# Gated cross-attention and feed-forward block: DMA transposes in place of TensorE transposes

## The diff under test

Normalised rows and probabilities stay in rows and are split there: ScalarE writes the first fp16 part, GpSimd subtracts for the second. SP then issues one DMA transpose for both parts of a tile (128 x 1024 fp16 for rows, 128 x 2048 for probabilities) from SBUF to SBUF. All TensorE transposes and the identity are gone, and so are the evictions with their splits from PSUM. The scale of the probabilities moves into the row sum. The output of the attention has two PSUM banks in place of one. The last attention product runs inside the first feed-forward batch, after chunk 1. The pieces of weights are cast in other tiles, several buffers lie elsewhere, and the first feed-forward batch is unrolled on TensorE and VectorE.

```diff
-PIECES_OF_PERIOD = ((0, 1), (), (2, 3), (4, 5))
+PIECES_OF_PERIOD = ((0, 1), (2, 3), (4, 5), ())
+LAST_ATTENTION_AT = 1
...
 SP
+            def transpose_rows(n):
+                m = n % 2
+                sp.wait_ge(x_lo_ready, n + 1)
+                if n < NT:
+                    if n >= 2:
+                        sp.wait_ge(scores_ready, n - 1)
+                    dst = xt[:, m].rearrange("p s c t -> p (s c) t")
+                else:
+                    i = n % TPB
+                    if n >= NT + TPB:
+                        sp.wait_ge(up_filled, (n - NT) // TPB * JCH)
+                    dst = x2t[:, :, :, i * P:(i + 1) * P].rearrange("p s c t -> p (s c) t")
+                sp.dma_start_transpose(dst, x_rows[m]).then_inc(xt_loaded[m], 16)
+            def transpose_probabilities(t):
+                m = t % 2
+                sp.wait_ge(p_lo_ready, t + 1)
+                if t >= 2:
+                    sp.wait_ge(attn_ready, t - 1)
+                sp.dma_start_transpose(pt[:, m].rearrange("p s q t -> p (s q) t"), p_rows[m]).then_inc(pt_loaded[m], 16)
...
+            load_batch(1)
+            transpose_rows(0)
+            transpose_rows(1)
+            load_batch(2)
+            load_batch(3)
+            load_piece(0, wait=False)
+            load_piece(1, wait=False)
+            for t in range(NT):
+                if t >= 1:
+                    transpose_probabilities(t - 1)
+                if t < NT - 2:
+                    transpose_rows(t + 2)
+                else:
+                    for i in range(2):
+                        transpose_rows(NT + 2 * (t - NT + 2) + i)
+                if t >= TPB:
+                    for r in PIECES_OF_PERIOD[t % TPB]:
+                        n = (t // TPB - 1) * PPW + r + 2
+                        if n < PIECES:
+                            load_piece(n)
+            transpose_probabilities(NT - 1)
...
+            for b in range(B - 1):
+                for i in range(3):
+                    transpose_rows(NT + (b + 1) * TPB + i)
+                store(b, 0)
+                transpose_rows(NT + (b + 1) * TPB + 3)
+                for i in range(1, TPB):
                     store(b, i)
...
 GpSimd
+            def second_part_of_rows(n, m):
+                pool.wait_ge(x_hi_ready, n + 1)
+                nc.gpsimd.tensor_tensor(x_rows[m][:, D:2 * D], xn[m], x_rows[m][:, 0:D], ALU.subtract) \
+                    .then_inc(x_lo_ready, 1)
+            def second_part_of_probabilities(i, m):
+                pool.wait_ge(p_hi_ready, i + 1)
+                nc.gpsimd.tensor_tensor(p_rows[m][:, HL:2 * HL], ex[m], p_rows[m][:, 0:HL], ALU.subtract) \
+                    .then_inc(p_lo_ready, 1)
...
 ScalarE
+            def rows(n, t, m, fresh=False):
+                if not fresh:
+                    act.wait_ge(x_lo_ready, n - 1)
+                normalise(xn[m], t).then_inc(xn_ready, 1)
+                if not fresh:
+                    act.wait_ge(xt_loaded[m], 16 * (n // 2) if isinstance(n, int) else 8 * (n - m))
+                act.wait_ge(xn_ready, n + 1)
+                nc.scalar.activation(x_rows[m][:, 0:D], xn[m], ACT.Copy).then_inc(x_hi_ready, 1)
...
+            def first_part_of_probabilities(i, m):
+                act.wait_ge(probs_ready, i + 1)
...
+                nc.scalar.activation(p_rows[m][:, 0:HL], ex[m], ACT.Copy).then_inc(p_hi_ready, 1)
+            def attention_period(i, k, scores, probs, ln_count=None, pieces=None):
+                if probs:
+                    first_part_of_probabilities(i - 1, (k + 1) % 2)
                 if scores:
...
+                    if isinstance(i, int) and i >= NT - 2:
+                        for n in (2 * i - NT + 4, 2 * i - NT + 5):
+                            rows(n, n - NT, n % 2)
+                    else:
+                        rows(i + 2, i + 2, k % 2)
+                if pieces is not None:
+                    cast_pieces(pieces, k)
...
 VectorE
+                if not isinstance(i, int) or i >= 2:
+                    dve.wait_ge(p_lo_ready, i - 1)
...
+                nc.vector.tensor_scalar(row_sum[:, m, :], row_sum[:, m, :], 1.0 / P_SCALE, None, ALU.mult) \
+                    .then_inc(row_scaled, 1)
...
 TensorE
-                        transpose_rows(xt_ps, xn[(k + 1) % 2]).then_inc(xt_filled, 1)
...
-                    for q in range(PAIRS):
-                        last = nc.tensor.transpose(pt_ps[:, q * P:(q + 1) * P],
-                                                   ex[(k + 1) % 2][:, q * P:(q + 1) * P], ident[:, :])
-                    last.then_inc(pt_filled, 1)
...
-                        transpose_batch(b + 1, x2t_ps)
+                        if len(parts) == 2 and isinstance(b, int) and b == 0 and j == LAST_ATTENTION_AT:
+                            attention_of(NT - 1, 3, B - 1)
...
-            pe.wait_ge(shifted_ready, NT)
-            transpose_batch(0, bank)
-            attention_period(NT, 0, B, False, True, True)
-            attention_period(NT + 1, 1, B, False, False, True)
...
             pe.wait_ge(big_ready, 1)
             general = pe.value_load(big[0:1, 0:1], min_val=0, max_val=1)
+            attention_of(NT - 2, 2, B - 1)
+            pe.wait_ge(shifted_ready, NT)
+            pe.wait_ge(piece_cast, PIECES)
```

More of the change, by code:

```diff
@@ L143, in gated_block @@
         xt = work[:, 7168:8192].bitcast(FP16).rearrange("p (i s c t) -> p i s c t", i=2, s=2, c=DCH)
[L144 to L146 removed]
+        sil = [work[:, i * S:(i + 1) * S] for i in range(2)]
+        hid = [work[:, 2048 + i * S:2048 + (i + 1) * S] for i in range(2)]
+        o_sb = [spare[:, i * D:(i + 1) * D] for i in range(TPB)]
         junk = g_region[:, 2 * at_end:2 * at_end + 4 * D]
@@ L150, in gated_block @@
         krt = spare[:, :].rearrange("p (q n) -> p q n", q=PAIRS)
-        xn2 = [spare[:, i * D:(i + 1) * D] for i in range(TPB)]
+        p_rows = [spare[:, m * HL:(m + 1) * HL].bitcast(FP16) for m in range(2)]
+        x_rows = [x_parts[:, m * 2 * D:(m + 1) * 2 * D] for m in range(2)]
         warm = spare[:, 0:256].bitcast(FP16)
@@ L193, in scores_ps, with out_ps @@
             return psum[:, (i % 2) * HL:(i % 2 + 1) * HL]
[L195 to L201, removed]
+        warm_ps = psum[:, 2048:2560]
+        def out_ps(t):
+            return psum[:, 3072 + (t % 2) * 512:3072 + (t % 2) * 512 + D]
         def gate_ps(j):
@@ L285, in gated_block @@
         xn_ready = sem("xn_ready")
-        xt_filled = sem("xt_filled")
-        xt_hi_ready = sem("xt_hi_ready")
-        xt_lo_ready = sem("xt_lo_ready")
+        x_hi_ready = sem("x_hi_ready")
+        x_lo_ready = sem("x_lo_ready")
+        xt_loaded = [sem(f"xt_loaded{m}") for m in range(2)]
         half_scores_ready = sem("half_scores_ready")
@@ L301, in gated_block @@
         row_sum_ready = sem("row_sum_ready")
+        row_scaled = sem("row_scaled")
         row_inv_ready = sem("row_inv_ready")
         probs_ready = sem("probs_ready")
-        pt_filled = sem("pt_filled")
-        pt_hi_ready = sem("pt_hi_ready")
-        pt_lo_ready = sem("pt_lo_ready")
+        p_hi_ready = sem("p_hi_ready")
+        p_lo_ready = sem("p_lo_ready")
+        pt_loaded = [sem(f"pt_loaded{m}") for m in range(2)]
         attn_ready = sem("attn_ready")
@@ L387, in _, with load_batch @@
                 sp.dma_start(x_tile(t), x_d[:, t, :]).then_inc(first_x_loaded[t], 16)
-            for g in range(1, B):
+            def load_batch(g):
                 sp.wait_ge(g_filled, 4 * g + 4)
                 sp.dma_start(x_res[:, TPB * g:TPB * g + TPB], x_d[:, TPB * g:TPB * g + TPB]).then_inc(x_loaded[g], 16)
-            def load_piece(m, r, wait=True):
+            def transpose_rows(n):
[11 more added lines that the diff above has]
+                sp.dma_start_transpose(dst, x_rows[m]).then_inc(xt_loaded[m], 16)
@@ L465, in _ @@
                                         .to_broadcast([P, H // 2, L]), ALU.mult).then_inc(ready, 1)
+            second_part_of_probabilities(0, 0)
             for k in range(1, TPB):
+                second_part_of_rows(k + 2, k % 2)
                 probabilities(k, k % 2)
-            with pool.Fori(1, B) as g:
+            with pool.Fori(1, B - 1) as g:
                 for k in range(TPB):
+                    second_part_of_rows(g * TPB + k + 2, k % 2)
                     probabilities(g * TPB + k, k % 2)
-            pool.wait_ge(tensor_max, 6)
-            nc.gpsimd.partition_all_reduce(all_max[:, 4:8], tens_max[:, 4:8], P, RMAX).then_inc(max_shared, 1)
+            for k in range(TPB):
+                t = (B - 1) * TPB + k
+                for n in ((t + 2,) if k < 2 else (NT + 2 * k - 4, NT + 2 * k - 3)):
+                    second_part_of_rows(n, n % 2)
+                if k == TPB - 1:
+                    pool.wait_ge(tensor_max, 6)
+                    nc.gpsimd.partition_all_reduce(all_max[:, 4:8], tens_max[:, 4:8], P, RMAX).then_inc(max_shared, 1)
+                probabilities(t, k % 2)
```

(121 more changed lines are left out.)

251 lines of the change are left out of this document (91 added, 160 removed).

## The computation

```python
def xattn(hidden_q, kv_c, ...):            # H=16 heads, 64 context rows, D=512
    q_hk  = (hidden_q @ Wq.T).reshape(b, s, H, K)
    q_big = einsum('bshk,hkq->bshq', q_hk, w_kc_q)
    kv_rope = kv_c * cos + rotate_half(kv_c) * sin
    q_r = einsum('bshq,hqr->bhsr', q_big, W_qr)
    k_r = einsum('bld,hdr->bhlr', kv_rope, W_kr)
    attn = softmax(einsum('bhsr,bhlr->bhsl', q_r, k_r), axis=-1)
    ctx_c = einsum('bhsl,bld->bhsd', attn, kv_rope)
    return einsum('bhsd,hkd->bshk', ctx_c, w_kc_kv).reshape(b, s, H * K) @ Wo.T

def ffn(x, ...):                           # integer weights less 128, times a scale; 1408 hidden
    return qlinear(silu(qlinear(x, wq_gate, s_gate)) * qlinear(x, wq_up, s_up), wq_down, s_down)

x = x + tanh(g_xattn[0]) * xattn(layernorm(x), ctx_512, ...)   # x: 4 x 512 x 512, fp32
x = x + tanh(g_ffn[0]) * ffn(layernorm(x), ...)
```

## Where the time went without the edit

| | |
|---|---|
| median of 3 runs | 521.92 us (521.57 to 523.49) |
| the profiled execution's own time | 522.95 us |
| its span | 521.2 us |
| PE busy | 507.0 us (97%), 2550 matmuls |
| DVE busy | 322.4 us (62%) |
| ACT busy | 212.6 us (41%) |
| POOL busy | 32.8 us (6%), 28 instructions |
| granted TensorE clock | 9 (tenths) in nearly all of 40 slices |
| DMA | 32.62 MB |
| scores' maximum on DVE, exponential on ACT, one tile | 1220 ns, 1148 ns |

### One profiled run, no edit

One profiled execution on the slowest core, in us unless ns is written; L12 is line 12 of the kernel. 1 busy time (PEld: TensorE's weight loads), 2 busy tenths in 40 slices (PEclk: granted clock), 3 DMA queues, 4 the chain that ended last, 5 costly groups with the idle time before them and its releaser, 6 DMA issues.

```text
span 521.2 us, 6878 instructions
## 1 busy us (share of the span) xinstructions
PE 507.0 (97%) x2550; PEld 262.1 (50%) x2550; DVE 322.4 (62%) x530; ACT 212.6 (41%) x269; POOL 32.8 (6%) x28
## 2 busy tenths in 40 slices
PE   8979999999999999999997999999999999999997
PEld 5624487545555555555562445444454445444444
DVE  1766899897699888988887444334453334334433
ACT  3577967432425442643461345114430444013410
POOL 0000000112111111211110000000000000000000
PEclk9999999999999999999998999999999999999999
DMA  8992032400021320122100000110001000110001
GB/s 267 420 388 101 23 130 91 162 1 0 2 80 29 114 78 2 60 80 82 27 33 3 1 1 1 40 40 0 0 5 56 20 0 0 40 42 0 1 20 62
DMA packets 10246, 32.62 MB, mean 63 GB/s; under 512 B 1904, under 2 KB 2416, under 8 KB 8816
## 3 DMA queue, kind: packets, MB, share of 16 engines
q1 hardware_dynamic: 9936, 32.16, 17.0%
q10 hardware_dynamic: 288, 0.16, 0.1%
HBM read 28.13 MB, written 4.19 MB: 62 GB/s over the span
## 4 chain that ended last, share of the span: by engine, by line
PE 82%; DVE 7%; ACT 4%; DMA 3%; issue 2%; SPq 1%; POOL 0%; DVEq 0%; ACTq 0%
PE psum L1283 30%; PE psum L1255 16%; PE psum L1304 15%; PE psum L1233 14%; DVE g_region L855 3%; DMA v_region<-in_wo 3%; PE psum L1245 3%; PE psum L1175 3%; ACT g_region L510 2%; PE psum L1131 1%; DVE v_region L743 1%; PE psum L1225 1%; ACT v_region L532 1%; PE psum L1107 1%; DVE x_stats L837 0%
## 5 line engine op out<-in xcount | busy, mean ns | idle before, releaser
L1283 PE MATMUL psum<-work,g_region 128*128 128x512 f16 x704 | 154.3, 382 | 2.1 <-issue 2.1
L1283 PEld LDWEIGHTS psum<-work,g_region 128*128 128x128 f16 x704 | 69.2, 98 | 86.7 <-issue 4.8
L1255 PE MATMUL psum<-v_region,work 128*128 (+1 forms) x384 | 85.5, 379 | 0.9 <-DVE x_res L930 0.9
L1233 PE MATMUL psum<-g_region,work 128*128 (+1 forms) x360 | 80.1, 379 | 0.0
L1304 PE MATMUL psum<-g_region,v_region 128*128 128x512 f16 (+1 forms) x374 | 76.7, 366 | 0.0
L1043 DVE SCALAR_TENSOR_TENSOR work<-psum,su,work 128x512 f32<-128x512 f32 x44 | 33.0, 751 | 59.8 <-PE psum L1283 59.8
L650 ACT ACTIVATE v_region<-work 128x512 f16<-128x512 f32 x44 | 27.7, 630 | 77.8 <-DVE work L1043 77.8
L1255 PEld LDWEIGHTS psum<-v_region,work 128*128 128x128 f16 x384 | 37.5, 98 | 43.1 <-issue 1.4
L647 ACT ACTIVATE work<-psum,sg 128x512 f32<-128x512 f32 x44 | 30.0, 681 | 66.0 <-PE psum L1283 66.0
L1304 PEld LDWEIGHTS psum<-g_region,v_region 128*128 128x128 f16 x374 | 36.6, 98 | 39.0
L1233 PEld LDWEIGHTS psum<-g_region,work 128*128 128x128 f16 x360 | 35.2, 98 | 39.1
(11 more groups left out here) (118 smaller groups left out, 461.0 us busy)
## 6 DMA issues: line engine op xcount, KB each, us to landing
work<-in_wffn SPq DMA_DIRECT2D x15, 512.0 KB, 3.7
x_res<-in_wq SPq DMA_DIRECT2D x4, 1024.0 KB, 16.1
out<-work SPq DMA_DIRECT2D x15, 256.0 KB, 2.0
g_region<-in_wkcq SPq DMA_DIRECT2D x4, 768.0 KB, 15.9
v_region<-in_wo SPq DMA_DIRECT2D x3, 1024.0 KB, 15.5
x_res<-in_x SPq DMA_DIRECT2D x3, 1024.0 KB, 4.7
g_region<-in_wqr SPq DMA_DIRECT2D x4, 384.0 KB, 14.4
g_region<-in_wkckv SPq DMA_DIRECT2D x1, 1024.0 KB, 7.4
```

The source lines that it names most:

```text
L1233: last = nc.tensor.matmul(scores_ps(k)[:, n * 512:(n + 1) * 512], xt[:, m, sx, c, :], g_at(sy, c, b, n), start=c == 0 and sx + sy == 0, st ...
L1255: last = nc.tensor.matmul(out_ps, pt[:, k % 2, sx, q, :], v_at(q, sy, bb), start=q == 0 and sx + sy == 0, stop=q == PAIRS - 1 and sx == 1)
L1283: done = nc.tensor.matmul(ps, columns(w, m, c * HID + j * P, P), x2t[:, sx, c, :], start=c == 0 and (sx, w) == parts[0], stop=c == DCH - 1 ...
```

## A guess before measuring

TensorE was taken to bound the kernel (507.0 of 521.2 us busy); gains of about 30 us from removed transposes and filled idle time, less about 10 us of waits, left 20 us: 503 us, range 492 to 520 us.

## On the chip

The kernel now needs 2.5% more time.

The changed kernel takes 535.24 us (median of 4 runs, 533.98 to 535.93) against 521.77 us before (median of 4 runs): ratio 1.0248, 95% interval 1.0218 to 1.0278. It is slower, where the prediction had 503 us and a gain.

The account below looks back on a forecast made before the run.

Parts of the forecast that it names:

- so it fits: Attention: scores' end to turned probabilities takes about 16 us, against four products, 20.7 us, in steady state.
- 3 to 6 us: Middle batches: VectorE, with piece maxima and statistics in the same tiles, holds TensorE up by 3 to 6 us.
- about 10 us of losses: Whole kernel: about 10 us of the roughly 30 us gain is not kept, leaving 20 us.
- the idle 2.15 us at this seam: Attention to feed-forward: moving the last attention product into the feed-forward stage fills most of TensorE's 2.15 us idle time.
- The removed TensorE work: Transposes leave TensorE: 1.31 us per attention tile, 21 us over 16; 7.6 us in row transposes at seam and batch boundaries.
- The estimate of 2.5 to 5 us for the larger transfer: Attention: the 0.5 MB transfer of a tile's probabilities takes 2.5 to 5 us; a plain 1 MB load took 4.7 us.
- the rival of 550 us: Attention: transposing transfers take 14 us per tile, the queue sets the pace, 550 us; chance of slower by over 0.5%: 0.14.
- The wait of some 5 us for the first tile's probabilities: First tile: its attention follows only two products, 10.4 us, so TensorE should wait some 5 us.

## Looking back

### Why the prediction was wrong

**The main cause: the casts of the feed-forward weight pieces had moved ahead of the exponential on ScalarE.** The prediction gave 503 us; the kernel took 535.2 us, against 521.8 us before. With the casts alone put back behind the exponential the changed kernel took 518.3 us, 0.9905 of the kernel before (0.9868 to 0.9942). In the timeline ScalarE begins the exponential of a tile only behind the casts that stand ahead of it, and these waited for their loads, 30.5 us in all (1.2 us with the casts put back); in one tile the shifted scores were ready at 145.71, the second cast began at 148.36 and the exponential at 149.42 (with the casts put back it began 0.04 us after the shift). What comes behind it on VectorE, the row sum, the residual and the maximum of the next piece, is late by as much, and the next load waits for that maximum, so the lateness is passed on until TensorE waits for the probabilities: 7.1, 8.9 and 5.9 us at three tiles. With the casts put back these were 3.5, 3.3 and 1.9 us.

**Step that failed: "so it fits".** The prediction added durations from the end of the scores to the turned probabilities, about 16 us, and set them against four products, 20.7 us. The durations were about right: GpSimd's subtraction 2.13 us (put at 1.9), the cast 1.06 us, the transfer 4.7 us (put at 2.5 to 5), and at ten of the sixteen tiles TensorE did not wait for the probabilities. In the tile ahead of the 7.1 us wait the steps themselves took 15.9 us, but from the end of the scores to the use of the turned probabilities 27.8 us went by (141.74 to 169.57). What the sum lacked was what stands in the same engines' programs between its steps: 1.5 us until VectorE began with the scores, 3.7 us of casts ahead of the exponential, 6.4 us until SP was past the piece load. The diff has the casts in their new place and the prediction did not speak of it. Its term for all of this, "3 to 6 us" for VectorE in the middle batches, measured 16.2 us of waits there, with 5.9 us more in the last batch. Altogether TensorE waited 36 us from its first scores on, and slower matmuls behind the waits cost 9 us more; the prediction had about 10 us of losses in all.

**A second step that was missing: the flag at the seam.** The diff put GpSimd's all-reduce of the weight maxima between two tiles' work. At this seam between attention and feed-forward, TensorE needs a flag made from these maxima before it goes on. The all-reduce began 5.98 us after GpSimd was free, TensorE waited 10.05 us, and the last probabilities waited too. With a copy in place of the all-reduce the kernel took 528.3 us, 6.9 us less. In the kernel before, the same all-reduce came when GpSimd had been idle for 9 us, and it began 0.14 us after its input. The prediction had the idle 2.15 us at this seam filled; instead it grew to 10.05 us.

**A third: TensorE was slower after long waits.** Five products behind waits of 2.2 to 10 us cost 8.9 us more than their 5.34 us each. The granted clock of the stage was 0.91 against 1.00 before. Not every such wait did this: with a copy in place of the all-reduce, the product behind a wait of 2.8 us took 5.35 us. The prediction priced a wait at its own length.

**What was right.** The removed TensorE work: an undisturbed tile takes 10.36 us, not 11.67 us, which is 21 us over 16 tiles, and a feed-forward batch takes 56.98 us, not 58.73 us. The estimate of 2.5 to 5 us for the larger transfer held too (4.7 us), and with it the judgement that the queue would not set the pace: the rival of 550 us had transfers of 14 us per tile, they took 3.1 and 4.7 us from issue to landing, and with plain copies in their place the kernel took 537.1 us, no less. The wait of some 5 us for the first tile's probabilities did not come; there TensorE waited 2.2 us, for the third tile's rows. Nor is it quite so that TensorE never waited in the attention stage before: it did twice, 0.8 and 0.9 us. The Trainium skill, in "Advanced Engine Details and Errata", section "X-Bar Transpose (TRN2)", says that transposing DMAs are as fast as regular ones. The traces agree for the rows by the median, 3.1 us transposed against 2.9 us plain, but not for the probabilities, 4.7 against 3.7 us; the quickest landings were 3.0 against 2.3 us and 4.3 against 2.9 us.

**The first theory after the result was wrong as well.** Finished probabilities lay 6.4 us before SP handed them to the queue, because a piece load stood ahead in SP's program. That is plain in the timeline, but taking the hold away gained next to nothing: with loads whose data nobody waited for, the kernel took 517.2 us with SP held and 516.8 us with SP free. What the hold costs while the casts still wait for data was not run. With the pieces only moved to the tiles of before, and the casts still ahead of the exponential, it took 532.7 us.

**What stays open.** Without the misplaced casts the kernel is still some 15 us above the forecast. The seam's 6.9 us belong there by their size, but the two edits were not run together. What is left, waits of 3.5, 3.3 and 1.9 us with slower matmuls behind them, no run took away, but the traces point at VectorE. In the tile of the normalisation SP hands over the finished probabilities 6.4 us late because VectorE has not yet taken a piece's maximum; with SP freed of that, TensorE waits 2.8 us one tile later, because VectorE begins with that tile's scores 8.3 us after they are finished. The prediction had 3 to 6 us for VectorE in the middle batches; with the casts put back TensorE waited 6.7 us there.

### What to carry to other kernels

When a diff reorders an engine's program, write down for every step of the critical chain what now stands ahead of it and what that waits for; here two casts of 1.15 us that waited for loads did more harm ahead of a softmax step than a new transfer of 4.7 us behind it. A chain that fits by the sum of its durations fits only if nothing in front of its steps can wait. The longest visible hold in a timeline need not be the cause: free it alone before believing it. Here it was 6.4 us long and only decided in which tile the wait fell.

### What the runs showed of the hardware

In the changed kernel GpSimd began a partition all-reduce 5.98 us after its last subtraction, with its inputs there for longer, and the next multiply (7.62 us idle) began 5.4 us after its own input was ready. In the other five runs that keep the all-reduce it began 5.8 to 6.2 us after the subtraction; a copy in its place began without delay. In the kernel before, after 8.97 us of idling, the same all-reduce started 0.14 us after its input:

```profile
276.88 0.39 POOL L473 PARTITION_ALL_REDUCE all_max<-tens_max  x1 [8.97 <-DVE tens_max L1003]
```

Small VectorE instructions stretched while GpSimd worked. The product of the two scale vectors took 0.14 us before and 2.04 us here (timeline of the changed kernel):

```profile
276.68 2.13 POOL L496 TENSOR_TENSOR spare<-work,spare 128x1024 f16<-128x1024 f32 x1 [1.17 <-ACT spare L646]
```

```profile
276.80 2.04 DVE L1029 TENSOR_TENSOR sgsu<-sg,su 128x11 f32<-128x11 f32 x1
```

Both end at about the same time, 278.81 and 278.84. The Trainium skill, in "SBUF — State Buffer", section "Who interferes with whom", says that a VectorE instruction with two inputs in SBUF contends with a GpSimd instruction that reads SBUF. This pair agrees with it.

TensorE's granted clock was 1.00 in the attention stage before, where no wait was over 1 us up to the 2.15 us at its end, and 0.91 in the changed kernel; 24 matmuls right behind a long wait took 6.8 to 8.0 us there, as if part of them ran at the lower of the two levels, 1.2 instead of 2.4 GHz. Without waits they took 5.34 us.
